# Decoder layer: in the last attention pass the scores use two pairs of PSUM banks and the next pair's scores stand between the turns of P; the slots of all passes are set anew

## The chip, the cores and the metric

One core of one Trainium2 chip runs the kernel. The metric is the device time of one execution in microseconds (us). TensorE is PE in the profile (its weight loads PEld), VectorE is DVE, ScalarE is ACT, GpSimd is POOL, SyncE is SP.

## The reference, cut to what matters

The input x has 16 sequences of 256 tokens with 256 features. Three stages follow each other, each with a residual and a layer norm:

```python
x = ln(x + gated(x))            # feature softmaxes, running sums, products; no heads
x = ln(x + cross(x, ctx))       # attention of each token to 120 context tokens, then a 1024x256 projection
x = ln(x + block(x))            # the part that the change touches, below

h = ln(x) ; q, k, v = h@Wq+bq, h@Wk+bk, h@Wv+bv            # 16 heads of 16 features
scores = where(causal, q @ k.T / 4, -inf)                  # 256x256 for each head of each sequence
o = softmax(scores) @ v
a = o @ Wo + bo + x
h2 = ln(a) ; logits = h2 @ Wr + br                         # 8 experts, the best two are kept
w = softmax(where(logits >= second best, logits, -inf))
block(x) = sum over experts of w * (gelu(h2 @ w1 + b1) @ w2 + b2) + a
```

## The kernel before, in words

**Two halves.** The front half computes everything up to `h2`, `a` and the routing for 8 blocks of 512 tokens (two sequences each). It scatters to DRAM, for each expert, the list of its tokens and weights. The back half then takes the experts one by one: gather the rows of h2, two matmuls, add the rows to the result; last comes a layer norm. The back half starts only when the front half has ended on all engines.

**Passes.** The front half is a software pipeline. In pass `it` stand the attention of block `it`, the output projection and the routing of block `it-1`, the cross stage of block `it+1` and the gated stage of block `it+2`. `blocks` (line 454 and on) writes the passes for each engine: "start" and "second" (no attention yet), "first" (pass 0), "steady" (passes 1 to 5, one hardware loop), "no gated" (pass 6), "no cross" (pass 7, the last with attention), and "end" (projection and routing of block 7). In the last attention pass PE has the attention of block 7 and the projection and routing of block 6, nothing else.

**Slots.** The attention is cut into 53 slots. It walks over 12 pairs p (`PAIRS`; a pair is 8 heads or 4 heads of one tile of 128 queries, in two banks) in rounds s = 0 to 13, and each round has four slots: slot 4s after what opens the round, 4s+1 after the first turn, 4s+2 after the second, 4s+3 after `weigh`. The other work is a list of numbered steps (`X_STEPS` 0 to 36: projection 0 to 4, gated stage 5 to 29, routing 30 to 36; `Y_STEPS` 39 to 66: the cross stage and q, k, v of the next block). `PLANS` says for each pass after which slot each step is issued, X_STEPS first, Y_STEPS second. The numbers order the instructions of each engine; they don't put in waits, which are semaphores of their own. At one slot the Y steps come ahead of the X steps.

**A round of the attention before**, on PE (lines 1289 to 1366): `scores(s)` waits until ACT has exponentiated pair s-1 (both use banks 0 and 1), writes the mask with two bf16 matmuls (L1301) and the scores (L1308). `turn_out` (L1348) follows where a tile's heads are complete. `turn(s-1, 0)` transposes the first half of P of the pair before into bank 2 (L1320), DVE copies it to SBUF (L1023), `turn(s-1, 1)` does the second half in the same bank once that copy is done, ACT copies it (L781), `weigh(s-1)` multiplies with v (L1340). DVE reduces the row maxima of the scores (L1000), ACT takes the exponential (L771). DVE's order in a round is: maxima of s, then for a complete tile the division (L1010, L1012), then the copy of the first half of P of s-1, then the steps of the slots.

**What else runs in the last two passes.** Step 3 (DVE) makes a = o@Wo + x2 (L1036) and its statistics. Then POOL takes the root (L591, in `root`), and step 4 (DVE) normalises to h2 (L500). Steps 30 to 36 turn h2, multiply it with the router's weights (L1393), pick the experts and compute the slots of the lists (the last operation, on the token numbers, is L1088). POOL has its own order, which holds in the trace of before and isn't written in slots that matter: `enlist(b)` is 32 indirect DMAs (L159, each issued by POOL) that write block b's list, and `free(b)` waits until all have landed. In pass 6 POOL does root and sums for block 5, `enlist(4)`, the two roots of the cross stage's norms (steps 55 and 57), `enlist(5)`. In pass 7 it does root and sums for block 6, `enlist(6)`. In "end" it takes the root for block 7, which is needed for all that is left.

## Time and profile before

| what | us |
|---|---|
| median of 3 runs (1669.02 to 1673.63) | 1669.71 |
| the profiled execution | 1667.66 |
| its span, first to last instruction | 1665.8 |
| around the span | 1.9 |

The profile is of one execution. In its page, section 1 gives the busy time of each engine, section 2 the course of it in 40 slices with the clock that TensorE was granted (2.4 GHz is 1.0, 1.2 GHz is 0.5), section 4 the chain that ended last, section 5 the costliest groups. PE is busy for 1394.8 us (84% of the span), DVE for 953.6, ACT for 651.7, POOL for 632.2. A view of stretches ("windows") gives the busy time of each engine in them and the mean granted clock; a timeline lists instructions in order of time, merged, with the idle time before them and what ended it.

### The profile page before, as it was taken

The numbers are of one execution on the slowest core, as the hardware profiler recorded it, in microseconds if no ns is written. First come the engines' busy times: TensorE is split into PE (matmuls) and PEld (weight loads), VectorE is DVE, ScalarE is ACT, GpSimd is POOL, SyncE is SP. The second block draws the span as 40 slices with busy tenths as digits, with TensorE's granted clock in tenths as the row PEclk, the third lists the DMA queues.
The fourth block names the chain that finished last, engine by engine and source line by source line (L and its number), as shares of the span: only waits on it lengthen the run. The fifth ranks groups of instructions, "written<-read, shape, count | busy, mean of one in ns | idle before, by whom it ended". The sixth has DMA issues, their size and how long they took to land. (4 is left out here: it accounts for less than half of the span.)

```text
span 1665.8 us, 30701 instructions
## 1 busy us (share of the span) xinstructions
PE 1394.8 (84%) x10140; PEld 1136.0 (68%) x10141; DVE 953.6 (57%) x2662; ACT 651.7 (39%) x1555; POOL 632.2 (38%) x545
## 2 busy tenths in 40 slices
PE   4598998998998998999988787527988999898891
PEld 2476666765766765766756555327988998898891
DVE  1445466467467466556655443226765777676674
ACT  1114434444344344354354343123444444444434
POOL 0102013434334335226214672643444454445343
PEclk9797998999999999999998786559999999999996
DMA  4200000000000000000001000044243334324227
GB/s 151 67 7 13 7 14 26 8 14 25 6 13 25 6 13 26 6 13 26 6 1 26 2 1 26 14 86 91 41 89 49 86 46 92 90 40 92 39 45 214
DMA packets 89137, 68.47 MB, mean 41 GB/s; under 512 B 36616, under 2 KB 82312, under 8 KB 89032
## 3 DMA queue, kind: packets, MB, share of 16 engines
q0 software_dynamic: 24768, 21.30, 8.2%
q1 hardware_dynamic: 43128, 33.02, 6.9%
q10 hardware_dynamic: 21184, 13.45, 3.4%
q8 instruction: 29, 0.48, 0.2%
q14 instruction: 28, 0.23, 0.1%
HBM read 44.10 MB, written 24.41 MB: 41 GB/s over the span
## 5 line engine op out<-in xcount | busy, mean ns | idle before, releaser
L159 POOL DMA_INDIRECT lists<-pairs,slot x288 | 281.6, 978 | 121.1 <-issue 93.5
L771 ACT ACTIVATE exp_scores<-ps,negmax_heads 128x256 f32<-128x256 f32 (+1 forms) x512 | 170.2, 430 | 254.0 <-DVE negmax_heads L1000 254.0
L1629 ACT ACTIVATE mid<-ps,b_of_expert 128x256 f32<-128x256 f32 x304 | 143.8, 475 | 287.6 <-PE ps L1764 275.9
L1000 DVE TENSOR_REDUCE negmax_heads<-ps 128x2 f32<-128x512 f32 (+1 forms) x192 | 123.6, 685 | 198.6 <-PE ps L1308 198.1
L1778 PE MATMUL ps<-w_hi,mid_hi 128*128 128x256 f32 x608 | 179.0, 294 | 31.4 <-DVE mid_lo L1696 31.4
L1778 PE MATMUL ps<-w_lo,mid_hi 128*128 128x256 f32 x608 | 175.2, 288 | 0.0
L1778 PE MATMUL ps<-w_hi,mid_lo 128*128 128x256 f32 x608 | 173.6, 286 | 0.0
L1320 PE MATMUL ps<-ident_sb,exp_scores 128*128 128x128 f32 x768 | 133.9, 302 | 46.3 <-DVE PT L1023 41.9
L1320 PEld LDWEIGHTS ps<-ident_sb,exp_scores 128*128 128x128 f32 x768 | 98.2, 155 | 98.6 <-issue 40.3
L1562 POOL DMA_INDIRECT h_gathered<-h_rows,list_in x78 | 78.0, 1000 | 220.0 <-DMA list_in<-lists 198.7
L1569 POOL DMA_INDIRECT r_rows<-y,list_out x80 | 134.2, 1677 | 55.0 <-issue 46.9
L1694 DVE CAST mid_hi<-mid 128x256 fp32r<-128x256 f32 x304 | 97.8, 322 | 99.1 <-ACT mid L1629 95.6
L1778 PEld LDWEIGHTS ps<-w_hi,mid_hi 128*128 128x128 f32 x608 | 118.4, 195 | 33.4 <-issue 24.1
L1696 DVE TENSOR_TENSOR mid_lo<-mid,mid_hi 128x256 fp32r<-128x256 f32 x304 | 129.8, 427 | 10.4
L1764 PE MATMUL ps<-h_hi,w_hi 128*128 128x256 f32 x608 | 124.8, 287 | 6.5 <-DVE h_lo L1683 3.7
L781 ACT ACTIVATE PT<-ps 128x512 f32<-128x512 f32 x96 | 57.5, 598 | 174.1 <-PE ps L1320 170.5
L1764 PE MATMUL ps<-h_lo,w_hi 128*128 128x256 f32 x608 | 124.9, 288 | 0.0
L1764 PE MATMUL ps<-h_hi,w_lo 128*128 128x256 f32 x608 | 123.1, 284 | 0.0
L1308 PE MATMUL ps<-self_kT,q_even_odd 32*128 32x256 f32 (+1 forms) x1024 | 122.8, 371 | 0.0
L1778 PEld LDWEIGHTS ps<-w_lo,mid_hi 128*128 128x128 f32 x608 | 118.4, 195 | 0.0
L1778 PEld LDWEIGHTS ps<-w_hi,mid_lo 128*128 128x128 f32 x608 | 118.1, 194 | 0.0
L591 POOL TENSOR_TENSOR lnc_rstd<-lnc_var_eps,eps_half 128x4 f32<-128x4 f32 x16 | 16.5, 1030 | 267.2 <-DVE lnc_var_eps L492 263.5
(208 smaller groups left out, 2804.3 us busy)
## 6 DMA issues: line engine op xcount, KB each, us to landing
raw_weights<-w ACTq DMA_DIRECT2D x24, 256.0 KB, 8.8
raw_odd<-w ACTq DMA_DIRECT2D x24, 256.0 KB
lists<-pairs,slot POOLq DMA_INDIRECT x288
x_tok<-x SPq DMA_DIRECT2D x8, 512.0 KB, 3.4
h_rows<-h2n_tok SPq DMA_DIRECT2D x8, 512.0 KB, 3.0
r_rows<-x_plus_a SPq DMA_DIRECT2D x8, 512.0 KB
r_tok<-r_rows SPq DMA_DIRECT2D x8, 512.0 KB, 7.5
out<-r_tok SPq DMA_DIRECT2D x8, 512.0 KB, 3.9
```

The source lines that it names most:

```text
L159: pool.indirect_dma_start(lists, bass.IndirectOffsetOnAxis(dst[:, j:j + 1], 0), pairs[:, j, :], None).then_inc(sem, 16)
L771: ins = act.activation(p2[:, s % 2, i, h * L:(h + 1) * L], ps[:, i, h * L:(h + 1) * L], ACT.Exp, bias=nm4[:, s % 2, i, h:h + 1])
L1000: dve.tensor_reduce(nm4[:, s % 2, i, 0:n], ps[:, i, :].rearrange("p (h k) -> p h k", h=n), AX.X, ALU.max, negate=True).then_inc(s_nm.sem, 1)
L1308: ins = pe.matmul(ps[:, i, h * L:(h + 1) * L], qz[rows_, head % 2, kc, t * P:(t + 1) * P], skT[rows_, kc, b * S:b * S + L], start=False, s ...
L1320: ins = pe.transpose(ps[:, 2, c * P:(c + 1) * P], p2[:, p % 2, i, c * P:(c + 1) * P], ident[:, :])
L1562: pool.indirect_dma_start(hg[:, h, :], None, h_rows, bass.IndirectOffsetOnAxis(li[:, h, 0:1], 0)).then_inc(hg_in.sem, 16)
L1569: pool.indirect_dma_start(r_rows, bass.IndirectOffsetOnAxis(lis[:, h, 0:1], 0), y[:, h, :], None, compute_op=ALU.add).then_inc(sc_done.sem ...
L1629: act.activation(mid[:, f % RING, :], ps[:, f % RING, 0:TE], ACT.Gelu, bias=b1e[:, j, f:f + 1]).then_inc(mid_sb.sem, 1)
L1694: dve.tensor_copy(midh[:, f % RING, :], mid[:, f % RING, :]).then_inc(mid_hi.sem, 1)
L1696: dve.tensor_tensor(midl[:, f % RING, :], mid[:, f % RING, :], midh[:, f % RING, :].bitcast(F32), ALU.subtract).then_inc(mid_lo.sem, 1)
L1764: ins = pe.matmul(ps[:, f % RING, 0:TE], w[:, kc, fs], h[:, kc, :], start=(i == 0 and kc == 0), stop=(i == 2 and kc == KC - 1))
L1778: ins = pe.matmul(ps[:, 5, h * D:(h + 1) * D], m[:, f % RING, hs], w[:, f, :], start=(f == 0 and i == 0 and h == 0), stop=(f == FT - 1 and ...
```

## The change

Three things, in the text of the kernel:

1. In the last attention pass odd pairs write their scores to banks 6 and 7 (`Y`, which the cross stage uses in the other passes), even pairs to banks 0 and 1. ACT and DVE read them there. The wait ahead of scores(p) becomes one for the exponential of pair p-2 (for p = 1: for the copy of v, which empties banks 6 and 7).
2. In that pass scores(s+1) is issued in round s: the mask and the first half between the two turns of pair s-1, the second half between the second turn and `weigh`. Nothing but `turn_out` opens the rounds from 1 on.
3. `PLANS` has other numbers in every pass. In "start" and "end" only one of the two lists of steps is woven, and there is no attention, so other numbers there leave the order of every engine's instructions as it is. No pass but the last gets or loses an instruction.

```diff
+            def scores_bank(it, p):
+                return Y if isinstance(it, int) and it == NBLK - 1 and p % 2 else 0
...
-                                    ins = act.activation(p2[:, s % 2, i, h * L:(h + 1) * L], ps[:, i, h * L:(h + 1) * L], ACT.Exp,
+                                    ins = act.activation(p2[:, s % 2, i, h * L:(h + 1) * L], ps[:, S0 + i, h * L:(h + 1) * L], ACT.Exp,
...
-                                dve.tensor_reduce(nm4[:, s % 2, i, 0:n], ps[:, i, :].rearrange("p (h k) -> p h k", h=n),
+                                dve.tensor_reduce(nm4[:, s % 2, i, 0:n], ps[:, scores_bank(it, s) + i, :].rearrange("p (h k) -> p h k", h=n),
...
+                    last = isinstance(it, int) and it == NBLK - 1
+
+                    def scores_wait(p):
                         if p == 0:
                             pe.wait_ge(qz_sb.sem, qz_sb.at(it))
                             pe.wait_ge(skT_sb.sem, skT_sb.at(it))
+                        elif not last:
+                            pe.wait_ge(s_p.sem, s_p.at(it, 2 * p))
+                        elif p == 1:
+                            pe.wait_ge(sv_sb.sem, sv_sb.at(it))
                         else:
-                            pe.wait_ge(s_p.sem, s_p.at(it, 2 * p))
+                            pe.wait_ge(s_p.sem, s_p.at(it, 2 * p - 2))
...
                     for s in range(NP + 2):
-                        if s < NP:
+                        if s < NP and not (last and s):
+                            scores_wait(s)
+                            scores_masked(s)
                             scores(s)
                         if s >= 2 and LAST[s - 2]:
                             turn_out(PAIRS[s - 2][0])
                         yield
                         if s == NP + 1:
                             return
+                        ahead = last and s + 1 < NP
                         if s:
                             turn(s - 1, 0)
+                        if ahead:
+                            scores_wait(s + 1)
+                            scores_masked(s + 1)
+                            scores(s + 1, 0, 2)
                         yield
                         if s:
                             turn(s - 1, 1)
+                        if ahead:
+                            scores(s + 1, 2, 4)
                         yield
                         if s:
                             weigh(s - 1)
```

The slots of the steps that the prediction speaks of, before and after:

| pass | step, engine | slot before | slot after |
|---|---|---|---|
| loop (1 to 5) | 21 to 21.75, PE, four products | 36 | 36, 37, 37, 37 |
| | 22 to 22.75, DVE, logits and maxima | 36 | 38 |
| | 23 and 23.5, PE, which wait for them | 38, 38 | 38, 39 |
| | 61 to 61.75, PE, q of the next block | 42 | 42, 44, 44, 44 |
| | 62 to 62.75, ACT, q out of PSUM | 42, 42, 43, 43 | 44, 44, 44, 45 |
| | 63 to 63.75, PE, k, into the same banks | 44, 44, 45, 48 | 46, 46, 47, 47 |
| no gated (6) | 56 and 56.5, DVE, normalise (behind POOL's root of step 55) | 44, 44 | 41, 41 |
| | 57 and 57.5, DVE, statistics | 45 | 42 |
| | 36, DVE, the list of block 5 | 46 | 43 |
| | 61 to 63.75, PE | 51 (64 and on at 52) | 49 |
| no cross (7) | 0 to 2.75, PE, projection | 0 to 13 | 0 to 8 |
| | 3.5 and 3.75, DVE, statistics | 15 | 10, 12 |
| | 4 and 4.5, DVE, h2 | 17 | 13 |
| | 30, PE | 22 | 17 |
| | 32 and 32.5, PE | 28 | 19, 21 |
| | 36, DVE, the list of block 6 | 33 | 26 |

## Rows read from the trace of the kernel before

**Rows 1.** Windows: one loop pass, pass 7, then to the end of the front.
```profile
core 0: us, PE busy (x) PEld busy (x) DVE busy (x) ACT busy (x) POOL busy (x), PEclk, DMA share, GB/s
739.90:859.40 119.50, 109.53 (x795) 79.73 (x794) 72.47 (x207) 51.46 (x133) 46.87 (x42) 0.96 0.04 11
...
967.03:1061.50 94.47, 70.75 (x519) 46.52 (x517) 37.75 (x88) 34.01 (x88) 47.34 (x47) 0.66 0.05 13
1061.50:1093.00 31.50, 14.04 (x62) 11.65 (x62) 11.56 (x55) 3.63 (x8) 11.70 (x11) 0.55 0.11 34
```

**Rows 2.** Timeline of PE, round 10 of the last pass; columns: start, time, what.
```profile
1038.79 0.61 PE L1301 MATMUL ps<-mask_sb,identb 128*128 128x256 bf16 x2
1039.33 2.08 PE L1308 MATMUL ps<-self_kT,q_even_odd 32*128 32x256 f32 x8
1041.34 1.11 PE L1320 MATMUL ps<-ident_sb,exp_scores 128*128 128x128 f32 x4
1043.49 1.09 PE L1320 MATMUL ps<-ident_sb,exp_scores 128*128 128x128 f32 x4 [1.03 <-DVE PT L1023]
1045.35 1.08 PE L1340 MATMUL ps<-PT,self_v 128*32 128x128 f32 x16 [0.78 <-ACT PT L781]
```

**Rows 3.** Timeline of PE, the same kinds of instruction in pass 6.
```profile
891.26 1.13 PE L1308 MATMUL ps<-self_kT,q_even_odd 32*128 32x256 f32 x8
...
894.15 0.60 PE L1320 MATMUL ps<-ident_sb,exp_scores 128*128 128x128 f32 x4
895.63 0.63 PE L1320 MATMUL ps<-ident_sb,exp_scores 128*128 128x128 f32 x4 [0.87 <-DVE PT L1023]
897.03 0.65 PE L1340 MATMUL ps<-PT,self_v 128*32 128x128 f32 x16 [0.78 <-ACT PT L781]
```

**Rows 4.** Windows: two stretches of the last pass.
```profile
984.00:996.00 12.00, 8.97 (x82) 6.10 (x80) 7.04 (x19) 3.95 (x9) 6.86 (x8) 1.00 0.03 2
1019.00:1061.50 42.50, 31.02 (x202) 18.76 (x202) 12.76 (x44) 11.82 (x28) 22.40 (x24) 0.50 0.03 2
```

**Rows 5.** Timeline of POOL, passes 6 and 7.
```profile
943.69 1.04 POOL L591 TENSOR_TENSOR lnc_rstd<-lnc_var_eps,eps_half 128x4 f32<-128x4 f32 x1 [3.65 <-DMA lists<-pairs,slot]
...
950.43 1.03 POOL L159 DMA_INDIRECT lists<-pairs,slot  x1 [0.72 <-DVE ids_sb L1088]
...
994.32 1.04 POOL L591 TENSOR_TENSOR ln_rstd<-ln_var_eps,eps_half 128x4 f32<-128x4 f32 x1 [3.61 <-DVE ln_var_eps L492]
...
1028.07 1.05 POOL L159 DMA_INDIRECT lists<-pairs,slot  x1 [26.85 <-DVE ids_sb L1088]
...
1034.71 0.96 POOL L159 DMA_INDIRECT lists<-pairs,slot  x1 [4.32 <-issue]
...
1075.78 1.04 POOL L591 TENSOR_TENSOR ln_rstd<-ln_var_eps,eps_half 128x4 f32<-128x4 f32 x1 [3.50 <-DMA lists<-pairs,slot]
```

**Rows 6.** Timeline of DVE: two normalisations, the last of the statistics of block 7.
```profile
944.84 1.38 DVE L500 TENSOR_SCALAR x_tok<-cross_hn,lnc_mean_var,lnc_rstd 128x256 f32<-128x256 f32 x4 [1.58 <-POOL lnc_rstd L591]
...
996.49 5.20 DVE L500 TENSOR_SCALAR h2n_tok<-a_tok,ln_mean_var,ln_rstd 128x256 f32<-128x256 f32 x4
...
1072.77 0.17 DVE L492 TENSOR_SCALAR ln_var_eps<-ln_mean_var 128x4 f32<-128x4 f32 x1
```

**Rows 7.** Timeline of PE: half of the projection, the router's product, the pass's end.
```profile
989.54 1.89 PE L1156 MATMUL ps<-mats_sb,oT 128*128 128x256 f32 x8
...
1015.51 1.85 PE L1393 MATMUL ps<-wr_sb,h2T 128*128 128x8 f32 x16
...
1059.58 1.11 PE L1348 MATMUL ps<-ident_sb,o_heads 128*128 128x128 f32 x4 [0.71 <-ACT o_heads L789]
1061.50 1.97 PE L1117 MATMUL ps<-ident_sb,o_tok 128*128 128x128 f32 x8 [0.81 <-DVE o_tok L1012]
```

**Rows 8.** Timeline of PE, loop pass: the two longest waits of rounds 9 to 13.
```profile
708.43 0.66 PE L1320 MATMUL ps<-ident_sb,exp_scores 128*128 128x128 f32 x4 [1.45 <-DVE PT L1023]
...
724.07 3.64 PE L1139 MATMUL ps<-cross_hT,mats_sb 128*128 128x512 f32 x4 [1.55 <-ACT q_even_odd L756]
```

More of the change, by code:

```diff
@@ L59 @@
 PLANS = {
-    "start": ((0, 1, 1, 1, 1, 1, 1, 1, 1, 3, 3, 6, 6, 6, 6, 6, 9, 9, 9, 9, 10, 10, 10, 10, 10, 10, 10, 10, 10,
[6 rows of a table removed]
-    "second": ((0, 0, 0, 0, 0, 0, 0, 0, 2, 2, 3, 3, 8, 8, 8, 9, 9, 9, 12, 12, 12, 12, 12, 16, 16, 17, 17, 19,
[6 rows of a table removed]
-    "first": ((0, 5, 5, 5, 5, 5, 5, 5, 5, 5, 5, 5, 6, 7, 7, 7, 7, 7, 9, 9, 9, 11, 12, 12, 13, 13, 13, 13, 18,
[6 rows of a table removed]
-    "steady": ((0, 0, 0, 0, 4, 4, 5, 5, 5, 5, 5, 5, 9, 9, 9, 10, 12, 12, 13, 14, 15, 15, 16, 17, 17, 18, 18,
[20 rows of a table removed]
-    "end": ((0, 0, 1, 1, 1, 1, 1, 1, 1, 1, 1, 1, 1, 1, 7, 7, 7, 7, 9, 9, 9, 9, 11, 11, 11, 11, 11, 19, 20, 20,
[6 rows of a table removed]
+    "start": ((0, 0, 0, 0, 0, 0, 0, 0, 0, 0, 0, 0, 0, 0, 0, 0, 0, 0, 0, 0, 0, 0, 0, 0, 0, 0, 0, 0, 0, 0, 1, 1,
[6 rows of a table added]
+    "second": ((0, 0, 0, 3, 3, 3, 3, 3, 3, 3, 4, 4, 5, 5, 6, 8, 8, 8, 8, 8, 8, 12, 12, 16, 16, 16, 16, 16, 17,
[6 rows of a table added]
+    "first": ((0, 0, 0, 0, 1, 2, 2, 2, 6, 6, 6, 6, 7, 7, 7, 7, 7, 7, 9, 9, 9, 11, 12, 12, 13, 13, 13, 13, 18,
[6 rows of a table added]
+    "steady": ((0, 0, 0, 0, 4, 4, 5, 5, 5, 5, 6, 6, 9, 10, 11, 11, 12, 12, 13, 14, 15, 15, 16, 17, 17, 18, 18,
[20 rows of a table added]
+    "end": ((0, 0, 0, 0, 0, 0, 0, 0, 0, 0, 0, 0, 0, 0, 0, 0, 0, 0, 0, 0, 0, 5, 5, 5, 5, 5, 5, 5, 5, 7, 11, 12,
[6 rows of a table added]
 }
@@ L764, in attention @@
                             L = P * (PAIRS[s][0] % 2 + 1)
+                            S0 = scores_bank(it, s)
                             for i in range(2):
@@ L1289, in attention @@
                 def attention(it):
-                    def scores(p):
-                        t = PAIRS[p][0]
-                        b, L = t // 2, P * (t % 2 + 1)
+                    last = isinstance(it, int) and it == NBLK - 1
+                    def scores_wait(p):
                         if p == 0:
@@ L1295, in scores, with scores_masked @@
                             pe.wait_ge(skT_sb.sem, skT_sb.at(it))
-                        else:
-                            pe.wait_ge(s_p.sem, s_p.at(it, 2 * p))
+                        elif not last:
+                            pe.wait_ge(s_p.sem, s_p.at(it, 2 * p))
+                        elif p == 1:
+                            pe.wait_ge(sv_sb.sem, sv_sb.at(it))
+                        else:
+                            pe.wait_ge(s_p.sem, s_p.at(it, 2 * p - 2))
+                    def scores_masked(p):
+                        L = P * (PAIRS[p][0] % 2 + 1)
+                        S0 = scores_bank(it, p)
                         for i in range(2):
-                            pe.matmul(ps[:, i, :].rearrange("p (e k) -> p e k", k=L)[:, :, L - P:L], identb[:, :],
+                            pe.matmul(ps[:, S0 + i, :].rearrange("p (e k) -> p e k", k=L)[:, :, L - P:L], identb[:, :],
                                       mask[:, 0:1, :].to_broadcast([P, 512 // L, P]), start=True, stop=False, skip_group_check=True)
-                        for h in range(512 // L):
+                    def scores(p, a=0, z=4):
+                        t = PAIRS[p][0]
+                        b, L = t // 2, P * (t % 2 + 1)
+                        S0 = scores_bank(it, p)
+                        for h in range(512 // L * a // 4, 512 // L * z // 4):
                             for i in range(2):
@@ L1307, in scores @@
                                 rows_ = slice(row0, row0 + 2 * HD)
-                                ins = pe.matmul(ps[:, i, h * L:(h + 1) * L], qz[rows_, head % 2, kc, t * P:(t + 1) * P],
+                                ins = pe.matmul(ps[:, S0 + i, h * L:(h + 1) * L], qz[rows_, head % 2, kc, t * P:(t + 1) * P],
                                                 skT[rows_, kc, b * S:b * S + L], start=False, stop=True, skip_group_check=True)
-                        ins.then_inc(s_ps.sem, 1)
+                        if z == 4:
+                            ins.then_inc(s_ps.sem, 1)
                     def turn(p, i):
```

88 rows, old and new, of the table PLANS are left out of this document.

## The prediction

> **What bounds the kernel now.** I read the page for the whole, windows for the passes, and timelines of PE, DVE and POOL for the last two passes and one loop pass. The chain that ended last covers only the last 1% of the span, so it can't tell what limits the front half; the timelines have to. The windows [rows 1] show a loop pass with PE busy for 109.5 of 119.5 us at a mean clock of 0.96: there PE is the bound. In pass 7 it is busy for only 70.8 of 94.5 us, and the clock is 0.66. A round there [rows 2] takes 7.6 us (1038.79 to 1046.4), in which PE waits 1.03 us for DVE's copy of P and 0.78 us for ACT's. It never waits for the exponential: the scores of one pair and the turns of the pair before already alternate. So the round is PE's own work at the slow clock plus two copies.
>
> The second bound is POOL. It is done with block 5's list and takes block 6's root at 994.32, begins block 6's list at 1028.07, and is free at 1075.78, when it takes the root of block 7 [rows 5]. DVE had that root's input ready at 1072.94 [rows 6]. POOL was thus late by only 2.8 us, but it was the later one. All that follows the root (17.2 us to 1093.0, then the back half) moves with it, one for one.
>
> **The last pass: what the new order saves on PE.** Removed: the 1.03 and 0.78 us. The mask and half of the scores (0.61 + 1.04 = 1.65 us at 1.2 GHz) cover the first, the other half (1.04 us) the second. The exponential of a pair now has a whole round, so the new waits on pair p-2 cost nothing; what hides them is the round itself (ACT and DVE are busy for 34.0 and 37.8 of 94.5 us [rows 1]). A full round becomes 7.6 - 1.8 = 5.8 us at 1.2 GHz. With the durations of the same kinds in pass 6 (turns 0.60 and 0.63, `weigh` 0.65, scores 1.13 [rows 3], the mask half of 0.61) it is 3.3 us at 2.4 GHz; second half-scores of 0.57 us leave about 0.2 us of ACT's copy bare: 3.5 us.
> Added: the scores no longer stand ahead of `turn_out`, so ACT's copy of the output is bare at three tile ends, 0.71 us each, as at the end now [rows 7].
> The work of block 6 that lay in the gaps no longer does.
>
> **The last pass: what POOL lets through.** Here I walk the new order in absolute times of the trace.
> - Pass 6: step 56 is put at slot 41 instead of 44, but its root waits until block 4's list has landed, 943.69 [rows 5]. DVE was at that step just in time before (1.58 us of waiting, at 944.84 [rows 6]). Three slots earlier it comes some 6 us too soon and stands there with the next maxima and the next copy of P queued behind it, so PE stops too. The statistics and block 5's list (steps 57, 36) now also precede that copy. I cost it at +4 us for the start of pass 7 (967 to 971; bounds 0, if earlier steps slow DVE that much, and +8). It is hidden, for POOL starts block 5's list at about the same 950, needs 43.9 us for it (950.43 to 994.32), and is free at about 994 in either case.
> - Step 4 of block 6 is at slot 13 instead of 17. Up to there PE has four and a half scores of 1.4 us, five turns of 0.6, two `weigh`, a `turn_out` of 2.1, the turns (1.0) and products (2 x 1.89 [rows 7]) of the projection, and 2.3 us of waits at the start for the exponential and the copies of o: about 20 us at 2.4 GHz, so it is there at 991: DVE waits for POOL's root (done at 994.9), then normalises. Beside POOL's sums that takes 5.20 us [rows 6] against 1.38 us for the same form in the row above. Then 1.3 us of maxima and 0.7 us of copy: `turn(3, 1)` stands at about 1002. The new order has lost its lead here; in the old one this round was over.
> - From 1002 on PE has: the rest of round 4 (1.9 us fast, 3.2 slow), six full rounds (6 x 3.5 = 21.0 or 6 x 5.8 = 34.8), rounds 11 and 12 without scores (2 x 3.5 = 7.1 or 2 x 5.1 = 10.2), three `turn_out` with their waits (0.71 + 1.11 + 0.81 us each at 1.2 GHz [rows 7]: 6.2 or 7.9), and the routing (turns of 8 blocks, 1.97 us at 1.2 GHz, and the product, 1.85 at 2.4 [rows 7], with 0.4 for the rest: 3.2 or 6.0). Sum 39.4 us at 2.4 GHz, 62.1 at 1.2 GHz. I take two thirds of it as fast: 47 us, the attention ends at 1049, and the statistics of block 7 come 11.4 us later (1061.50 to 1072.94), at 1060.
> - Block 6's list begins after step 36, now at slot 26: the rest of round 4, round 5, most of round 6 and the routing are 11.5 us fast or 19.7 slow, mixed 14.2; 2 us on DVE (an estimate: ten or so small operations of 0.17 us as at 1072.77 [rows 6]) and 0.4 us of waits make it 1018.6. POOL needs 47.7 us for it, 1028.07 to 1075.78, of which 4.32 us is a stall between two issues [rows 5], which I keep. Root of block 7: **1066.3 instead of 1075.8, -9.5 us**. POOL decides, by 6 us. Bounds: all fast and no stall -17; all slow, and then the attention decides (1064 + 11.4), -0.4.
>
> **The clock.** In 984 to 996 PE was granted 1.00 with 8.97 us busy in 12; in 1019 to 1061.5 0.50 with 31.0 in 42.5 [rows 4]. The share of busy time is about the same, so it alone doesn't say which the new rounds get. They are denser than either, as the loop passes are (0.96 [rows 1]), so I lean to 2.4 GHz.
> The Trainium skill, TensorE: Matmul & The Clock Gate, section "A second HAM failure mode: psum-queue depth-cycling", says the opposite for this kind of change: a kernel that cycles through PSUM banks leaves PE short idle times between groups, and its clock swings between the levels. By that rule the last pass would be the all-slow bound, -0.4 us; no row of before has the alternating banks.
>
> **The loop passes.** Only orders move. k (63) now stands behind `turn(10, 0)`, `turn(10, 1)` and the copies of q, so the wait of 1.55 us [rows 8] goes: -1.55. Three of four products of step 21 now cover the 1.45 us wait, but DVE's logits come two slots later, directly ahead of PE's step 23 that needs them: I take the new wait as equal to the old one, plus 0.35 us for what follows it. Sum -1.2 us a pass, -6 for five. Bounds: both waits gone, -3.0 x 5 = -15; the 1.55 stays and a second 1.45 comes in, +7. "second" and "first" have the same kinds of moves once each: 0, within 2 either way. "start" and "end" keep their order: nothing.
>
> **Sum** against the profiled execution: 1667.66 - 9.5 - 6 = 1652.2. It is 2.05 us under the median of the runs, so the median after is **1654**.
>
> **Rivals.**
> A. *Attention decides, POOL is early* (0.15). DVE is not early at step 4, the clock is high throughout, the list starts by 1015 without the stall: -17, and -8 from the loop: 1669.7 - 25 = 1645. For it: block 5's list took 43.9 us and not 47.7 [rows 5]. Against: POOL is late in the trace already.
> B. *The clock stays at 1.2 GHz in the last pass* (0.14). Rounds of 5.8 us: -0.4, with -6 from the loop 1663. For: 42.5 us at 0.50 in the trace. Against: denser rounds. This is also what the page's rule gives.
> C. *The loop's numbers do nothing* (0.08): only -9.5: 1660. The new waits would be as long as the old ones.
> D. *Slower: DVE stands in front of PE.* (0.09) Place: steps 22 and 23 in the loop, step 56 in pass 6, step 4 in pass 7, where a DVE wait has a copy of P queued behind it. Price: 1.45 us x 5 in the loop, and pass 6's stall of 8 us reaching block 5's list, +4, while the last pass gives back nothing: 1669.7 + 11 = 1681; it decides once a loop pass is over 121 us, or block 5's list starts after 960.
> My forecast has 0.54.
>
> **Range and chances.** 0.3%, 5 us, is about what a measurement of this kernel can tell from no change. The forecast's own bounds give 1669.7 - 17 - 11 = 1642 to 1669; with A inside and B inside I say **1641 to 1669**. Faster: the forecast, A, C, and half of B lies under 1664.7, less what the forecast's upper tail takes: 0.80. Same: 0.12. Slower: 0.08.
>
> **What would show it.** In the profile after: rounds of pass 7 without a wait for DVE's copy, 5.8 us at 0.5 or 3.5 at 1.0; DVE waiting for POOL's root at its step 4 near 991 to 995 and at step 56 for 4 to 8 us; block 6's list starting near 1018 less the loop's gain; at the last root POOL released by the landing of the lists, several us after the statistics. Loop passes of 118.3 us without the wait for q. Wrong if the loop pass is not shorter, if the last root waits for DVE, or if PE still waits for P's copies.

## The result, and the profile after

| what | before | after |
|---|---|---|
| median of 4 runs each on one chip | 1671.67 (1669.02 to 1676.06) | 1654.92 (1654.37 to 1656.04) |
| the profiled execution | 1667.66 | 1654.91 |
| its span | 1665.8 | 1653.1 |

The ratio is 0.990, 95% interval 0.987 to 0.992: faster by 16.8 us in the medians and by 12.7 us between the two spans that are read here (the profiled execution of the kernel before is 4.0 us below its median, that of the kernel after is at its median). Line numbers of the kernel after are higher by 4 to 29: maxima L1005, copies of P L1028 and L786, mask L1315, scores L1327, turns L1340, `weigh` L1360, `turn_out` L1368, root L595.

The front half is split at the first mask of each pass, at the turn of `o_tok` that ends the attention, and at POOL's first instruction of the back half (L1538; L1567 in the kernel after):

| stretch | before | after | difference |
|---|---|---|---|
| up to the start of pass 1 | 259.8 | 260.2 | +0.4 |
| passes 1 to 5 (the loop) | 600.2 | 593.2 | -7.0 |
| pass 6 | 107.1 | 108.1 | +1.0 |
| pass 7, attention | 94.5 | 88.6 | -5.8 |
| from there to the end of the front half | 31.7 | 28.6 | -3.1 |
| back half | 572.6 | 574.4 | +1.8 |

Windows of the kernel after: the fifth loop pass, pass 7, then to the end of the front half (columns as in [rows 1]).

```profile
735.95:853.38 117.43, 111.17 (x794) 82.39 (x792) 71.56 (x207) 51.33 (x133) 46.91 (x42) 0.94 0.05 11
961.45:1050.09 88.64, 75.13 (x519) 47.96 (x518) 39.39 (x88) 33.46 (x88) 52.43 (x52) 0.63 0.06 13
1050.09:1078.65 28.56, 13.69 (x62) 11.41 (x62) 11.56 (x55) 3.62 (x8) 3.78 (x3) 0.62 0.11 37
```

PE has the same 519 instructions in a pass 7 that is 5.8 us shorter, yet it is busy for 75.1 us instead of 70.8: more of them ran at the low clock. Three windows of the same pass show where:

```profile
961.45:984.00 22.55, 18.93 (x143) 13.07 (x141) 11.57 (x25) 10.04 (x29) 15.34 (x16) 0.87 0.02 1
984.00:1002.00 18.00, 16.15 (x138) 11.01 (x138) 12.03 (x22) 7.17 (x18) 6.76 (x4) 0.69 0.18 60
1002.00:1050.00 48.00, 40.04 (x254) 23.87 (x242) 15.75 (x42) 16.25 (x42) 30.25 (x32) 0.50 0.03 2
```

From 1002 on the granted clock is 0.50, that is 1.2 GHz, with PE busy for 83% of the time. Timeline of PE there, a tile's end, one full round and the beginning of a round without scores:

```profile
1023.99 1.12 PE L1368 MATMUL ps<-ident_sb,o_heads 128*128 128x128 f32 x4 [0.72 <-ACT o_heads L794]
1026.01 1.09 PE L1340 MATMUL ps<-ident_sb,exp_scores 128*128 128x128 f32 x4 [0.90 <-DVE o_tok L1017]
...
1031.82 1.12 PE L1340 MATMUL ps<-ident_sb,exp_scores 128*128 128x128 f32 x4
1032.73 0.64 PE L1315 MATMUL ps<-mask_sb,identb 128*128 128x256 bf16 x2
1033.29 1.22 PE L1327 MATMUL ps<-self_kT,q_even_odd 32*128 32x256 f32 x4
1034.45 1.12 PE L1340 MATMUL ps<-ident_sb,exp_scores 128*128 128x128 f32 x4
1035.49 1.22 PE L1327 MATMUL ps<-self_kT,q_even_odd 32*128 32x256 f32 x4
1036.65 1.08 PE L1360 MATMUL ps<-PT,self_v 128*32 128x128 f32 x16
1037.66 1.12 PE L1340 MATMUL ps<-ident_sb,exp_scores 128*128 128x128 f32 x4
1039.65 1.09 PE L1340 MATMUL ps<-ident_sb,exp_scores 128*128 128x128 f32 x4 [0.87 <-DVE PT L1028]
```

The full round has no bracket at the end of any row: no wait. It takes 5.84 us (1031.82 to 1037.66) where the round of [rows 2] took 7.6. In the whole pass PE waits for a copy of P 0.26 us once among the rounds with scores, and 0.87 and 0.78 us in each of the two without. At each tile's end it waits 0.71 or 0.72 us for ACT's copy and 0.81 to 0.97 ahead of the next turn.

Timeline of POOL, to be laid beside [rows 5]:

```profile
934.93 1.04 POOL L595 TENSOR_TENSOR lnc_rstd<-lnc_var_eps,eps_half 128x4 f32<-128x4 f32 x1 [2.77 <-DMA lists<-pairs,slot]
...
941.40 1.03 POOL L159 DMA_INDIRECT lists<-pairs,slot  x1 [0.72 <-DVE ids_sb L1093]
...
984.42 1.04 POOL L595 TENSOR_TENSOR ln_rstd<-ln_var_eps,eps_half 128x4 f32<-128x4 f32 x1 [2.78 <-DMA lists<-pairs,slot]
...
1006.15 1.05 POOL L159 DMA_INDIRECT lists<-pairs,slot  x1 [14.82 <-DVE ids_sb L1093]
...
1012.92 0.96 POOL L159 DMA_INDIRECT lists<-pairs,slot  x1 [4.46 <-issue]
...
1061.27 1.05 POOL L595 TENSOR_TENSOR ln_rstd<-ln_var_eps,eps_half 128x4 f32<-128x4 f32 x1 [10.76 <-DVE ln_var_eps L492]
```

The last row is the one that changed its releaser. Before, POOL came to block 7's root when block 6's list had landed; now it has been idle for 10.76 us and waits for DVE's statistics. The end of the attention decides, not POOL. Timeline of DVE, the two normalisations of [rows 6]:

```profile
936.08 1.38 DVE L500 TENSOR_SCALAR x_tok<-cross_hn,lnc_mean_var,lnc_rstd 128x256 f32<-128x256 f32 x4 [1.67 <-POOL lnc_rstd L595]
...
985.57 6.22 DVE L500 TENSOR_SCALAR h2n_tok<-a_tok,ln_mean_var,ln_rstd 128x256 f32<-128x256 f32 x4 [1.89 <-POOL ln_rstd L595]
```

In pass 6 DVE waits for POOL's root as long as before (1.67 against 1.58 us), and in pass 7 for only 1.89 us.

In the loop both waits of [rows 8] are gone. Timeline of PE in the fifth loop pass: the two turns of round 9 with three of step 21's four products (x12) between them, PE's step 23 behind them, which waits 0.30 us for DVE's logits and maxima, and k behind the second turn of round 11:

```profile
819.75 1.03 PE L1161 MATMUL ps<-mats_sb,hT 128*128 128x256 f32 x4
821.52 0.63 PE L1340 MATMUL ps<-ident_sb,exp_scores 128*128 128x128 f32 x4 [0.74 <-DVE o_tok L1017]
821.98 2.75 PE L1161 MATMUL ps<-mats_sb,hT 128*128 128x256 f32 x12
824.58 0.60 PE L1340 MATMUL ps<-ident_sb,exp_scores 128*128 128x128 f32 x4
825.48 0.66 PE L1133 MATMUL ps<-ident_sb,hT 128*128 128x128 f32 x4 [0.30 <-DVE max L841]
...
840.46 0.65 PE L1340 MATMUL ps<-ident_sb,exp_scores 128*128 128x128 f32 x4
840.95 1.88 PE L1144 MATMUL ps<-cross_hT,mats_sb 128*128 128x512 f32 x4
```

A wait of 0.74 us for the division stands ahead of the first turn. From there to the end of the pass no row has a wait over 0.4 us.

### The profile page after: what moved, and what is told of

Read it like the earlier page. It is cut to its first block and busy times, and to the rows that moved or that the text cites. A ratio compares the mean times of both kernels' runs of the same rounds, so it can differ in the third digit from the quotient of the medians.

```text
span 1653.1 us, 30701 instructions
## 1 busy us (share of the span) xinstructions
PE 1402.0 (85%) x10140; PEld 1143.6 (69%) x10141; DVE 951.6 (58%) x2662; ACT 650.8 (39%) x1555; POOL 631.5 (38%) x545
## 5 line engine op out<-in xcount | busy, mean ns | idle before, releaser
L159 POOL DMA_INDIRECT lists<-pairs,slot x288 | 282.1, 980 | 109.6 <-issue 94.0
L1005 DVE TENSOR_REDUCE negmax_heads<-ps 128x2 f32<-128x512 f32 (+1 forms) x192 | 123.5, 685 | 189.0 <-PE ps L1327 183.3
L1340 PE MATMUL ps<-ident_sb,exp_scores 128*128 128x128 f32 x768 | 138.8, 311 | 39.9 <-DVE PT L1028 27.3
L1340 PEld LDWEIGHTS ps<-ident_sb,exp_scores 128*128 128x128 f32 x768 | 102.3, 161 | 88.7 <-issue 37.4
L1807 PEld LDWEIGHTS ps<-w_hi,mid_hi 128*128 128x128 f32 x608 | 119.1, 196 | 26.4 <-issue 21.9
L786 ACT ACTIVATE PT<-ps 128x512 f32<-128x512 f32 x96 | 57.6, 600 | 186.5 <-PE ps L1340 186.5
L1327 PE MATMUL ps<-self_kT,q_even_odd 32*128 32x256 f32 (+1 forms) x1024 | 124.0, 369 | 0.0
L1807 PEld LDWEIGHTS ps<-w_hi,mid_lo 128*128 128x128 f32 x608 | 118.6, 195 | 0.0
L595 POOL TENSOR_TENSOR lnc_rstd<-lnc_var_eps,eps_half 128x4 f32<-128x4 f32 x16 | 16.5, 1030 | 265.4 <-DVE lnc_var_eps L492 262.6
```

Source lines behind the costliest of these rows:

```text
L159: pool.indirect_dma_start(lists, bass.IndirectOffsetOnAxis(dst[:, j:j + 1], 0), pairs[:, j, :], None).then_inc(sem, 16)
L1005: dve.tensor_reduce(nm4[:, s % 2, i, 0:n], ps[:, scores_bank(it, s) + i, :].rearrange("p (h k) -> p h k", h=n), AX.X, ALU.max, negate=True ...
L1327: ins = pe.matmul(ps[:, S0 + i, h * L:(h + 1) * L], qz[rows_, head % 2, kc, t * P:(t + 1) * P], skT[rows_, kc, b * S:b * S + L], start=Fal ...
L1340: ins = pe.transpose(ps[:, 2, c * P:(c + 1) * P], p2[:, p % 2, i, c * P:(c + 1) * P], ident[:, :])
L1807: ins = pe.matmul(ps[:, 5, h * D:(h + 1) * D], m[:, f % RING, hs], w[:, f, :], start=(f == 0 and i == 0 and h == 0), stop=(f == FT - 1 and ...
```

## The experiments

The kernels were measured in three groups of four, each group beside the kernel before, and medians are compared inside a group only. The single runs of a kernel spread over 5 to 23 us there, so the milestones of the traces carry the argument. They are collected in a table behind the last experiment. The ratios are estimated from all runs of both kernels and need not be the quotient of the two medians (0.998 for "last pass" below). Each kernel has one profile, and the clock differs between executions of one program (experiment 5), so a few us of attention time alone don't tell two kernels apart.

**1. The order alone, the slots alone, the loop alone, the last pass alone.** The change is taken apart: `scores_bank` and the new rounds on the one side, `PLANS` on the other.

```diff
 order only:    the changed code, and
-PLANS of after
+PLANS of before
 slots only:    the kernel before, and
-PLANS of before
+PLANS of after
 loop slots:    the kernel before, and
-"steady" of before
+"steady" of after
 last pass:     the changed code and "no cross" of after, and
-all other PLANS of after
+all other PLANS of before
```

> The new order of the last attention pass with all slots as before. Theory (two paths meet at the last root: the attention with 11.4 us of statistics behind it, and POOL's list of block 6): the attention gets 5 to 9 us shorter, but step 36 stays at slot 33, so block 6's list starts at about 1026 and lands at 1071 to 1074; POOL decides, the gain is 2 to 5 us (ratio 0.997 to 0.999). Rival (only the attention counts): the gain is the attention's own, 6 to 9 us (0.995 to 0.9965). Rival (the order brings nothing, all came from the slots): 1.000.

> All new slots, with the order and the banks of the last pass as before. Theory: the loop brings 7 us and pass 6 gives 1 back, as in the traces; in the last pass step 36 at slot 26 takes POOL off the path (2.8 us), the attention stays at about 94.5 us: 8 to 9 us faster in all (0.9945 to 0.9955). Rival (the slots of the last pass are only right with the new order, and DVE's step 4 at slot 13 stops PE): the last pass gets longer by 3 us or more, 3 to 5 us in all (0.997 to 0.998).

> The kernel before with the new slots of the loop pass alone. Theory: passes 1 to 5 take 1.4 us less each, as the starts of the passes in the two traces say, 7 us in all (0.996). Rival (the five passes differ by chance of the clock's windows, the mean of 118.6 against 120.0 us is noise): 0.999 to 1.001. Rival (the predicted mechanism, 1.2 us a pass): 6 us, which this run can't tell from 7; the trace can, by the wait for the copies of q.

> The kernel before with the new order and the new slots of the last attention pass, all other passes as before. Theory: attention 5.8 us shorter and POOL off the path (2.8 us), 8.6 us (0.995). Rival (pass 7 gains only because pass 6 hands it block 5's list early): block 5's list is in the way at step 4 for 5 us longer, the gain is 3 to 5 us (0.997 to 0.998).

Medians, with the kernel before at 1671.95: order only 1663.8 (ratio 0.995, 0.992 to 0.997), slots only 1668.4 (0.997, 0.994 to 0.999), loop slots 1662.9 (0.995, 0.992 to 0.998), last pass 1667.9 (0.995, 0.992 to 0.997). Each part is worth something, and by its median none is worth the whole, though three of the intervals reach down to 0.992, where that of the whole ends. The medians of order only and loop slots gained 8.2 and 9.1 us, more than the 2 to 5 and the 7 that were expected; slots only and last pass gained 3.5 and 4.1, as their rivals said.

The traces say more. The loop's slots alone shorten a loop pass from 120.0 to 117.4 us. The order alone shortens the attention of pass 7 by 8.6 us, but POOL is then the later one by 7.8 us (DVE's statistics end at 1066.48, the root starts at 1074.26), and of the 8.6 only 4.3 reach the end of the front half. The new slots without the new order lengthen the attention by 11.4 us. The reason that its rival gave, DVE standing at step 4, is not in the trace: DVE waits there for 0.42 us. Of the 11.4 us, 8.1 are PE being busy for longer at a lower clock (0.60 against 0.66) and 3.3 are idle time; why the clock is lower stays open. And with order and slots of the last pass, but pass 6 as it was, the attention is no shorter than before. Timeline of DVE and of PE in that kernel:

```profile
997.47 6.20 DVE L500 TENSOR_SCALAR h2n_tok<-a_tok,ln_mean_var,ln_rstd 128x256 f32<-128x256 f32 x4 [8.23 <-POOL ln_rstd L595]
```

```profile
1003.73 1.97 PE L1122 MATMUL ps<-ident_sb,h2n_tok 128*128 128x128 f32 x8 [10.90 <-DVE h2n_tok L500]
```

DVE stands at step 4 (slot 13) for 8.23 us, because POOL has block 5's list until 996.3, and PE behind it for 10.9. In the changed kernel these waits are 1.89 and 1.48 us: there the same POOL is free 23.0 us after the pass starts, here 29.2. Two things make these 6.2 us. Block 5's list starts 16.5 us ahead of pass 7 and not 20.0, which the slots of pass 6 decide; and its last landing comes 5.45 us after the last issue and not 2.78; why, is open.

**2. Half of block 5's list left out**, on the kernel "last pass": the test of that reading.

```diff
+                    if isinstance(b, int) and b == NBLK - 3:
+                        z = TB * E // 2
                     scatter(pool, range(a, z), scattered.sem)
...
-                    pool.wait_ge(scattered.sem, scattered.at(b + 1))
+                    short = 16 * TB * E // 2 if isinstance(b, int) and b >= NBLK - 3 else 0
+                    pool.wait_ge(scattered.sem, scattered.at(b + 1) - short)
```

> The new order with the new slots of the last pass alone (as in the run before of that name), and 16 of block 5's 32 list writes left out, so that the lists are incomplete. Theory 1, block 5's list is what held the last pass: POOL takes block 6's root as soon as its input is there, about 989 instead of 996.3, the normalisation starts at about 990 and the projection's wait of 10.9 us on PE shrinks to 3 or less; the attention takes 86 to 88 us instead of 94.8. Theory 2, DVE's slow normalisation beside POOL's sums is what costs: DVE is still late by 5 us or more and the attention stays above 91 us.

The root of block 6 comes 19.9 us after the start of the pass instead of 29.2, POOL having waited 16.3 us for DVE, and PE's next row of L1125 (`turn` of h2n) starts at 991.98 without a wait. So POOL's list was what held DVE, and DVE what held PE. But the attention takes 90.2 us, not 86 to 88: with the wait gone the mean granted clock of the pass is 0.60 instead of 0.68, and PE is busy for 78.4 us instead of 71.5. PE's idle time in the pass fell by 11.5 us, and 4.6 came through; the rest is longer busy time at the lower clock. Whether taking the wait away lowered the clock is not shown: one pair of profiles can't tell that from chance.

**3. Half of block 6's list left out**, on the changed kernel and on the one before (the same edit with `NBLK - 2` in both places).

> The changed kernel with 16 of block 6's 32 list writes left out (incomplete list). Theory 1, block 7's statistics decide its root: POOL is idle by about 1030, the root still waits for DVE and comes about 1061, the front ends at 1078.6 within 1 us. Theory 2, POOL's DMAs slow PE or DVE (queue or memory contention) or decide the root: the attention or the root comes over 1.5 us earlier.

> The kernel before with 16 of block 6's 32 list writes left out. Theory 1, POOL was late by 2.8 us and no more: the root comes at about 1073 instead of 1075.8 and waits for DVE, the front ends at 1090.3 instead of 1093.2. Theory 2, POOL was the real limit (9.5 us to be had, as the prediction counted): the root comes before 1070.

On the changed kernel POOL waits 26.99 us for DVE's statistics at the last root, which is still the later one, as theory 1 has it. The root came 11.3 us earlier in absolute time all the same, which would meet theory 2's number: 7.4 us of it lie ahead of pass 7 and 3.9 behind its start, where the attention took 84.0 us at a mean clock of 0.70 instead of 88.6 at 0.63, with PE's order the same. The changed kernel without any edit did nearly that when it was run again (below: 85.4 us), so I don't put it down to the list. On the kernel before, the root now waits for DVE (20.53 us), and it comes 11.3 us after the end of the attention instead of 14.3: POOL's part of 3 us is gone. Its attention was 3.9 us longer in that run, so from the start of pass 7 the front half gained nothing (127.0 us against 126.1). In both, and in experiment 2, the back half is 7 to 9 us shorter than in the kernel that each is made from; the lists are incomplete there, and the medians are not used.

**4. One more product in rounds 7 to 12**, on the changed kernel; its result is not used.

```diff
+                        if last and s >= 7:
+                            if s == 7:
+                                pe.wait_ge(pos_sb.sem, pos_sb.at(it - 1))
+                            for _ in range(1):
+                                pe.matmul(ps[:, X + 1, 0:256], ident[:, :], hqT[:, 0, 0:256], start=True, stop=True)
```

> The changed kernel with one more product of float32 (128x256 by 128, result not used) in each of the rounds 7 to 12 of the last pass. Theory 1, the clock falls because PE is not busy enough, and a fuller PE gets 2.4 GHz back: granted clock over 0.8 in 1020 to 1050, rounds of about 4 us, the attention ends 8 us or more earlier. Theory 2, the fill does not matter (PE was already without gaps at 1.2 GHz): clock 0.50 as before, each round longer by 0.9 us, the attention ends 4 to 6 us later, and so does the front.

Median 1638.9 (1637.2 to 1641.9), ratio 0.982, 0.976 to 0.988: the lowest of all. In its trace the attention takes 82.8 us at a mean clock of 0.81, and a round at 2.4 GHz can be seen for the first time:

```profile
1020.78 0.60 PE L1340 MATMUL ps<-ident_sb,exp_scores 128*128 128x128 f32 x4
1021.22 0.38 PE L1315 MATMUL ps<-mask_sb,identb 128*128 128x256 bf16 x2
1021.53 0.70 PE L1327 MATMUL ps<-self_kT,q_even_odd 32*128 32x256 f32 x4
1022.25 0.63 PE L1340 MATMUL ps<-ident_sb,exp_scores 128*128 128x128 f32 x4
1022.81 0.70 PE L1327 MATMUL ps<-self_kT,q_even_odd 32*128 32x256 f32 x4
1023.66 0.65 PE L1360 MATMUL ps<-PT,self_v 128*32 128x128 f32 x16
1024.24 0.70 PE L1400 MATMUL ps<-hqT,ident_sb 128*128 128x256 f32 x2
1024.77 0.60 PE L1340 MATMUL ps<-ident_sb,exp_scores 128*128 128x128 f32 x4
```

The round takes 3.99 us, of which the added product takes 0.53: 3.46 without it. The clock was high from the start of the pass, 0.81 in the mean already before the first added product, so not all of the pass's 0.81 can come from the product. And POOL decides again (its timeline):

```profile
1046.18 1.05 POOL L595 TENSOR_TENSOR ln_rstd<-ln_var_eps,eps_half 128x4 f32<-128x4 f32 x1 [3.51 <-DMA lists<-pairs,slot]
```

That is 47.9 us after the first issue of block 6's list (998.29), and 1.3 us after the end of DVE's statistics (1044.85). The 3.51 us in the bracket are POOL's idle time since its last issue and not the distance to DVE.

**5. The changed kernel again; the banks alone; scores around the output's turns; those with the added product.**

```diff
 banks only:
-                        if s < NP and not (last and s):
+                        if s < NP:
-                        ahead = last and s + 1 < NP
+                        ahead = False
 quarters, at the end of a tile:
+                            scores_wait(s + 1)
+                            scores_masked(s + 1)
+                            scores(s + 1, 0, 1)
                             turn_out(PAIRS[s - 2][0])
+                            scores(s + 1, 1, 2)
...
                             turn(s - 1, 0)
+                            scores(s + 1, 2, 3)
...
                             turn(s - 1, 1)
+                            scores(s + 1, 3, 4)
```

> The changed kernel once more, unchanged, as the base of this call. Theory 1, its clock in the last pass is a property of the order of the work: granted clock 0.50 from 1002 to 1045 relative to a pass start of 961, attention 88 to 89 us, median within 3 us of 1655. Theory 2, the clock there varies from run to run (with half of a list left out it rose at about 1025 though PE's order was the same): the attention of this profile may take 84 us, and the runs spread over 10 us or more around 1640 to 1655.

> The changed kernel with the scores of the last pass back at the head of each round; odd pairs still in banks 6 and 7, waiting for pair p-2. Theory 1, the second pair of banks alone buys nothing, since PE never waited for the exponential: as with the new slots alone, attention 100 to 106 us, waits for both copies of P in each round, front 12 to 17 us later than in the changed kernel. Theory 2, the banks are what helps: attention under 93 us.

> The changed kernel with, at three tile ends, the mask and a quarter of the scores ahead of the turns of the output, a quarter behind them, and the rest between and behind the turns of P. Theory 1, the waits of 0.71 us for ACT's copy and of 0.90 ahead of the next turn are bare and get covered, while the copies of P in those rounds lose part of their cover: attention 2 us shorter, with the last root waiting for DVE, front ends 2 us earlier. Theory 2, the exponential or the maxima are not ready that early: a wait of about the same length moves ahead of the mask, gain 0 or a loss of 1 us.

> Both the quarters and the one extra product in rounds 7 to 12. Theory 1, the fill holds the clock again (over 0.8 where the changed kernel has 0.50) and POOL's last list decides: within 3 us of the run with the extra product alone, some 10 us or more faster than the changed kernel in this call. Theory 2, the clock of the run with the extra product was chance: 0.50, and slower than the quarters alone by 3 to 5 us.

Medians, with the kernel before at 1671.53: changed kernel again 1645.5 (1638.7 to 1654.2; ratio 0.984, 0.980 to 0.988), banks only 1665.7 (0.997, 0.994 to 1.000), quarters 1651.7 (0.988, 0.984 to 0.993), quarters and product 1648.0 (0.985, 0.980 to 0.989).

*Changed kernel again.* Theory 2. Windows of 10 us of its pass 7:

```profile
1008.10:1018.10 10.00, 7.59 (x74) 4.65 (x75) 5.00 (x9) 6.14 (x18) 4.54 (x5) 1.00 0.04 3
1018.10:1028.10 10.00, 9.10 (x49) 5.25 (x48) 3.36 (x6) 3.34 (x9) 7.56 (x9) 0.56 0.03 2
1028.10:1038.10 10.00, 7.47 (x53) 4.57 (x53) 2.67 (x4) 2.76 (x6) 7.56 (x9) 0.50 0.05 3
```

The same program had 0.50 throughout this stretch in the first profile and 1.00 in a part of it here. The attention took 85.4 us. POOL's last issue ended at 1050.97, and with the 3.5 us to the landing that the list takes in the kernel before, POOL would have been free at about 1054.5 (an estimate); DVE was ready at 1054.57. Here the two bounds are level.

*Banks only.* Theory 1: attention 106.3 us, against 105.9 with the slots alone. Its rounds are those of before, with the same two waits (timeline of PE):

```profile
1048.87 0.61 PE L1315 MATMUL ps<-mask_sb,identb 128*128 128x256 bf16 x2
1049.41 2.08 PE L1327 MATMUL ps<-self_kT,q_even_odd 32*128 32x256 f32 x8
1051.42 1.11 PE L1340 MATMUL ps<-ident_sb,exp_scores 128*128 128x128 f32 x4
1053.57 1.09 PE L1340 MATMUL ps<-ident_sb,exp_scores 128*128 128x128 f32 x4 [1.03 <-DVE PT L1028]
1055.43 1.08 PE L1360 MATMUL ps<-PT,self_v 128*32 128x128 f32 x16 [0.78 <-ACT PT L786]
```

One wait goes with the banks. In the kernel before, PE stands in round 1 for the exponential of the first pair (timeline of PE):

```profile
971.72 0.61 PE L1301 MATMUL ps<-mask_sb,identb 128*128 128x512 bf16 x2 [2.42 <-ACT exp_scores L771]
```

With the banks alone it does not. But 1.42 us for ACT's copy of o stand at about that place, and PE's idle time up to round 8 is 15.1 us against 15.7 with the slots alone. Apart from that the second pair of banks is only what makes the new order possible.

*Quarters.* The waits at a tile's end shrink from 0.72 to 0.18 us and from 0.90 to nothing, but the pair behind has two wide heads, of which no quarter is left for the first copy, and 0.88 us is bare there:

```profile
1016.52 1.12 PE L1368 MATMUL ps<-ident_sb,o_heads 128*128 128x128 f32 x4 [0.18 <-ACT o_heads L794]
1017.57 1.22 PE L1327 MATMUL ps<-self_kT,q_even_odd 32*128 32x256 f32 x4
1018.72 1.11 PE L1340 MATMUL ps<-ident_sb,exp_scores 128*128 128x128 f32 x4
1020.71 1.08 PE L1340 MATMUL ps<-ident_sb,exp_scores 128*128 128x128 f32 x4 [0.88 <-DVE PT L1028]
```

Attention 87.5 us, inside the spread of the changed kernel (88.6 and 85.4); the median is 6.1 us above the changed kernel's, with intervals that overlap. So neither theory is shown.

*With the added product.* The clock is high again (mean 0.77 in the pass, 1.00 from 1024.3 to 1034.3), the attention takes 83.4 us, and POOL decides, by 0.9 us (statistics to 1059.82, root at 1060.72). But the median is not lower than the changed kernel's beside it, so theory 1's 10 us are not there.

The milestones, in us; the last three columns count from the start of pass 7. The bracket names what released POOL at block 7's root and how long POOL had been idle:

| kernel | loop pass, mean | pass 6 | attention of pass 7 | its PEclk | root of block 6 | root of block 7 (waited for) | end of front |
|---|---|---|---|---|---|---|---|
| before | 120.0 | 107.1 | 94.5 | 0.66 | 27.3 | 108.8 (DMA 3.5) | 126.1 |
| after | 118.6 | 108.1 | 88.6 | 0.63 | 23.0 | 99.8 (DVE 10.8) | 117.2 |
| after, again | 117.2 | 111.9 | 85.4 | 0.68 | 22.1 | 96.6 (DVE 3.7) | 113.9 |
| order only | 120.7 | 106.9 | 85.9 | 0.70 | 26.0 | 104.4 (DMA 3.5) | 121.8 |
| slots only | 117.1 | 113.0 | 105.9 | 0.60 | 27.2 | 117.0 (DVE 17.6) | 134.4 |
| loop slots | 117.4 | 109.8 | 94.4 | 0.66 | 27.3 | 108.2 (DMA 3.3) | 125.6 |
| last pass | 120.0 | 107.2 | 94.8 | 0.68 | 29.2 | 106.1 (DVE 11.0) | 123.5 |
| last pass, half list 5 | 119.9 | 108.1 | 90.2 | 0.60 | 19.9 | 101.7 (DVE 11.2) | 119.1 |
| before, half list 6 | 119.5 | 107.2 | 98.4 | 0.64 | 26.5 | 109.6 (DVE 20.5) | 127.0 |
| after, half list 6 | 117.2 | 108.2 | 84.0 | 0.70 | 22.7 | 95.9 (DVE 27.0) | 113.3 |
| one more product | 116.4 | 108.2 | 82.8 | 0.81 | 22.9 | 92.5 (DMA 3.5) | 109.8 |
| banks only | 117.6 | 116.2 | 106.3 | 0.58 | 25.5 | 117.2 (DVE 17.5) | 134.6 |
| quarters | 117.2 | 108.0 | 87.5 | 0.66 | 22.6 | 99.3 (DVE 10.8) | 116.7 |
| quarters and product | 116.8 | 116.2 | 83.4 | 0.77 | 22.3 | 96.4 (DMA 3.4) | 113.8 |

The clock can be taken out of this. From the first turn of round 8 to the end of the attention PE has the same 158 instructions in every kernel without the added product. Windows of that stretch, in this order: before, after, after again, one more product (whose 168 instructions have the added ones in them). A window also counts the few that reach into it:

```profile
1024.25:1061.50 37.25, 25.97 (x160) 15.79 (x158) 10.70 (x25) 10.46 (x23) 22.40 (x24) 0.50 0.03 2
1017.37:1050.09 32.72, 26.29 (x162) 15.56 (x159) 9.07 (x16) 10.18 (x23) 24.80 (x27) 0.50 0.04 2
1013.59:1043.52 29.93, 23.33 (x163) 13.96 (x159) 9.35 (x17) 10.34 (x23) 22.80 (x24) 0.60 0.04 3
1010.53:1036.49 25.96, 20.42 (x169) 12.90 (x168) 8.68 (x15) 9.15 (x21) 19.73 (x21) 0.85 0.04 2
```

At a clock of 0.50 the stretch takes 37.25 us in all five profiles with the old order (before, loop slots, before with half of list 6, slots only, banks only) and 32.7 in all four with the new one (order only, last pass, last pass with half of list 5, after); the quarters have 32.3. So the order alone is worth 4.5 us here at the same clock, whatever the slots and the banks. A higher clock adds to that: the same work took 28.3 us at 0.68 in the changed kernel with half of list 6. The loss of the slots alone lies wholly ahead of the stretch: 68.6 us from the start of the pass to it, against 57.2 before.

## Why the prediction came out, and where its steps failed

The forecast of 1654 was met by 1654.9, but by a sum in which misses of opposite sign cancelled, and not a second time: the same kernel, run again, had 1645.5 beside 1671.5, a gain of 26.0 us (ratio 0.984, 0.980 to 0.988) where the first measurement showed 16.8. Both lie in the stated range; that the first came within 1 us is luck.

**The round on PE: right.** 5.8 us at 1.2 GHz was said, 5.84 measured; 3.5 at 2.4 GHz was said, 3.46 measured. The waits for the copies of P are gone from full rounds but for 0.26 us once, and the bare 0.71 us at three tile ends was there. At the same clock the order is worth 4.5 us from round 8 on. "It never waits for the exponential" holds for every round but round 1: there PE waited 2.42 us for it, which the prediction has only among its "waits at the start", and the banks alone, which take that wait away, shortened nothing.

**The loop, -1.2 us a pass: too small.** Over the nine profiles with the new slots a loop pass takes 116.4 to 118.6 us, 117.3 in the mean, over the five with the old ones 119.5 to 120.7, 120.0 in the mean: -2.7 us a pass, -13.6 for five. The step that failed is "I take the new wait as equal to the old one": the new wait is 0.30 us in the place of 1.45. What the prediction gave as its bound, both waits gone at -3.0 a pass, is what happens. The profile after showed only -7.0 since one of its passes took 123.7 us at a clock of 0.92.

**Pass 6: the mechanism did not occur.** DVE was to come 6 us too early to step 56 and to stand there. It came 2.3 us earlier relative to the start of the pass, and POOL's root 2.2 us earlier, so the wait stayed at 1.67 us. Nor was the rest "hidden": block 5's list started 20.0 us ahead of pass 7 and not 16.6, and POOL was free 23.0 us into pass 7, 4.3 earlier than before (1.0 from the longer pass, 0.4 from an earlier root of block 5, 1.8 from the stretch of block 4's list, 0.3 from the steps behind it, 0.9 from block 5's list). The 43.9 us that the prediction took for block 5's list end at a root that waited for DVE [rows 5]; where the landing released the root, that list took 42.8 to 43.2 us, and once 45.7. The prediction had it free at 994 with the pass starting at 971, the same 23 us, but by a pass that was to be 4 us longer. What those 4 us are worth it did not see. Experiments 1 and 2 show that where block 5's list ends late (there by 6.2 us against the changed kernel, 2.7 of them from a late landing), step 4 at slot 13 costs 8.2 us on DVE and 10.9 on PE, and the attention of that profile is no shorter than before.

**Step 4 and `turn(3, 1)`: right.** It was to stand 31 us into the pass and did at 32.3 (993.74). DVE waited for POOL's root, then took 6.22 us for the normalisation, for which 5.20 had been taken. This lies beside POOL's sums and copy, 985.46 to 991.33, and is 1.38 us for the same form in pass 6, where POOL does no sums. The 5.20 us of [rows 6] were not the price to take: there DVE began 1.14 us after POOL's sums did, and a DVE that has waited for the root begins with them (0.11 us behind). In both traces DVE ends 0.5 us after POOL's copy, so its time goes by POOL's end. All eleven profiles with such a wait have 6.2 us, the three without it 5.2 to 5.3. The Trainium skill, SBUF — State Buffer, section "Who interferes with whom", says that when DVE runs in a mode that uses two ports, the one of DVE and GpSimd that issues first has the shared pair of ports for its whole instruction, and the other waits. The rows agree so far that DVE ends only when POOL has; no run here separates that lock from another cause.

**What follows it: the clock was wrong, and the last bound with it.** Two thirds of the remaining attention were to be at 2.4 GHz, 47 us; it took 56.4, which by the prediction's own sums, 39.4 fast and 62.1 slow, is three quarters slow. The reason given, that denser rounds get the clock as the loop passes do, does not hold: full rounds without a gap stayed at 0.50. In the second profile of the same kernel a part of the stretch had 1.00, so it is not fixed by the order either.

**"POOL decides, by 6 us": wrong in the profile after**, where POOL would have been free at 1006.15 + 47.9 = 1054.0 and DVE was ready at 1061.2. It is right once the clock is high: with the added product POOL decides, by 1.3 us, and the root comes 92.5 us into the pass. In the second profile of the changed kernel the two are level. The bounds stand within some 7 us of each other, and the clock chooses.

**The sum.** What rival A is named for (the attention decides) came in with rival B's clock. Rival A's own condition would not have brought it about: a list that starts at 1015 and has no stall frees POOL at 1058.4, and with all of the attention fast DVE is ready at 1052.8 by the prediction's sums. The prediction had -6 from the loop and -9.5 from the last two passes. The two profiles show +0.4 before the loop, -7.0 in it, +1.0 in pass 6 and -8.9 behind the start of pass 7: -14.5, of which -7.9 stand against the -9.5. Pass 6 was 3.0 us better than said, and block 6's list began 44.7 us into pass 7 and not 47.6, but the root of block 7 came 99.8 us into it and not 95.3, since the attention at the low clock decided. The misses cancelled, loop, pass 6 and list being better than said, the clock worse. The Trainium skill, TensorE: Matmul & The Clock Gate, section "A second HAM failure mode: psum-queue depth-cycling", was weighed as the argument for the slow clock. The low clock came, but its reason does not fit the rows: it speaks of short idle times between groups and of a clock that swings, and here the full rounds have no wait and the clock is at 0.50 for 48 us. Nor do the alternating banks go with it: the stretch from round 8 on is at 0.50 in the kernel before too, and with the new slots the old order had a mean of 0.58 in the pass with the alternating banks and 0.60 without them.

**Open.** Whether a fuller PE keeps the clock up. Both profiles with the added product have the highest clocks (0.81 and 0.77 against 0.63, 0.68, 0.70 and 0.66 of the four profiles of this order without it and with all new slots). From round 8 on the two have 0.85 and 0.83, the seven profiles of the new order without it 0.50 five times, 0.60 and 0.68. But the medians with it, 1638.9 in one group and 1648.0 in another, don't stand apart from the changed kernel's 1645.5. No version tried is shown to be faster than the changed kernel.

## What to carry to other kernels

Fill the gap of a copy with the next item's work rather than with a second buffer alone: the second pair of banks shortened nothing until the scores stood between the turns. A reordering and its slots belong together: the same slots came with 11 us more attention under the old order, and with pass 6 as it was the attention was no shorter than before. In the second case the cause is shown, an engine's step put ahead of what its releaser could do by then; in the first most of it is a lower clock, whose cause is open. When a step is moved behind a wait for another engine, ask also what that engine does next: the step then starts together with it, and may run at the pace of both. Before a gain is booked at 2.4 GHz, sum it at both levels, and see which engine decides at each.

## What had not been expected of the hardware

The clock of one and the same program differs from execution to execution in the same stretch (0.50 throughout, or 1.00 for 10 us), and with it the attention by 3 us and more. Pass 6 has the same order in the eight profiles with all the new slots: it took 108.0 to 108.2 us at a clock of 0.91 in four of them, and 111.9 to 116.2 at 0.82 to 0.86 in the other four. PE is idle for 20.9 us in the pass of 108.1 and for 20.4 in those of 111.9 and 116.2, so all of the difference is busy time. Taking a wait of 10.9 us away went with 4.6 us, the granted clock being 0.60 and not 0.68. The back half, whose instructions are the same in all kernels, took 568.1 to 578.8 us in those with complete lists; such a spread, 10.7 us, is not far below the 14.5 that the change was worth in the front half, and only milestones inside a trace get below it.
